# Four cross-attention layers: masked scores computed two units ahead, division moved in front of the masked maxima

### What does this kernel compute?

```python
# second layer: 32 heads of 8, 8 key heads, b=16, l=s=128
q = hidden_state @ Wq + bq
k = encoder_hidden_state @ Wk + bk
v = encoder_hidden_state @ Wv + bv
...
scores = jnp.einsum('bkgld,bksd->bkgls', q, k) * scale
scores = scores + encoder_attention_mask[:, :, None, :, :]
attn = jax.nn.softmax(scores, axis=-1)
out = jnp.einsum('bkgls,bksd->bkgld', attn, v)
...
out = out @ Wo + bo
x = out + hidden_state
mu = jnp.mean(x, axis=-1, keepdims=True)
var = jnp.mean(jnp.square(x - mu), axis=-1, keepdims=True)
return (x - mu) * jax.lax.rsqrt(var + EPS) * gamma + beta
```

### What was edited?

In the second layer TensorE computes the scores for the maxima of unit n+2 in the place of unit n, after the first side steps and the transposition of the outputs, and before it transposes unit n's scores; before, it computed those of unit n+1 at the start. VectorE in the place of unit n does the first side steps, divides for unit n-2, and takes the maxima of unit n+2; before, it took the maxima of unit n+1 first. The subtractions of unit n+1 stand where they stood. The clamping of the mask (MK) is placed no later than four places before an iteration's end. The other layers keep their order, apart from how the banks of `ps_d` are counted where layers meet. The core of the diff:

```diff
+AHEAD_ITERS = tuple(range(GROUPS, 2 * GROUPS))
...
-        found[at].append(key)
+        found[min(at, places - 4) if key[0] == "MK" else at].append(key)
...
+        def ahead(n):
+            return 2 if n < N and units[n][0] in AHEAD_ITERS else 1
...
# TensorE
                 for n in range(N + 2):
-                    if n < N and not is_masked(n):
+                    if n < N and not is_masked(n) and ahead(n) == 1:
                         turn_maxima(n)
-                    if n + 1 < N:
+                    if n + 1 < N and ahead(n + 1) == 1:
                         for f in range(2):
                             scores_for_maxima(n + 1, f)
+                    for key in beside[n, 0] if n < N else ():
+                        side_step(key)
+                    if n >= 2 and ahead(n) == 2:
+                        turn_outputs(n - 2)
+                    if n + 1 < N and ahead(n + 1) == 2 and not is_masked(n + 1):
+                        turn_maxima(n + 1)
+                    if n + 2 < N and ahead(n + 2) == 2:
+                        for f in range(2):
+                            scores_for_maxima(n + 2, f)
                     if n < N:
-                        for key in beside[n, 0]:
-                            side_step(key)
                         if is_masked(n):
                             turn_scores(n)
                         else:
                             scores_less_maxima(n)
-                    if n >= 2:
+                    if n >= 2 and ahead(n) == 1:
                         turn_outputs(n - 2)
                     if 1 <= n <= N:
                         weighted_values(n - 1)
...
# VectorE
-                    if n + 1 < N:
+                    if n + 1 < N and ahead(n + 1) == 1:
                         maxima(n + 1)
-                    for h in range(2):
-                        if h == 1 and n >= 2:
-                            divide(n - 2)
-                        for key in beside[n, h] if n < N else ():
-                            side_step(key)
+                    for key in beside[n, 0] if n < N else ():
+                        side_step(key)
+                    if n + 2 < N and ahead(n + 2) == 2 and not is_masked(n + 2):
+                        maxima(n + 2)
+                    if n >= 2:
+                        divide(n - 2)
+                    if n + 2 < N and ahead(n + 2) == 2 and is_masked(n + 2):
+                        maxima(n + 2)
+                    for key in beside[n, 1] if n < N else ():
+                        side_step(key)
```

More of the change, by code:

```diff
@@ L302, in is_masked @@
             return 0 <= n < N and layer_of(units[n][0]).float_mask
-        att_uses = []
+        def ahead(n):
+            return 2 if n < N and units[n][0] in AHEAD_ITERS else 1
+        att_uses = [[("MT", 0)]] if ahead(0) == 2 else []
         for n in range(N + 2):
[L306 to L309, removed]
+            outputs = [("OT", n - 2)] if n >= 2 else []
+            if n < N and not is_masked(n) and ahead(n) == 1:
+                att_uses.append([("MT", n)])
+            turned = [("MT", n + 1)] if n + 1 < N and ahead(n + 1) == 2 and not is_masked(n + 1) else []
+            if ahead(n) == 2:
+                att_uses += [outputs + turned] if outputs or turned else []
+            else:
+                att_uses += [use for use in (turned, outputs) if use]
+            if 1 <= n <= N:
+                att_uses.append([("PV", n - 1)])
+        att_use_of = {key: n for n, use in enumerate(att_uses) for key in use}
         halves = [(n, f) for n in range(N) for f in range(2)]
@@ L880, in att_take @@
                     n = att_use_of[key]
-                    if n >= 2:
-                        kind, u = att_uses[n - 2]
-                        g = {"MT": mt_out, "PV": pv_out, "OT": ot_out}[kind]
-                        pe.wait_ge(g.sem, g.at(u))
+                    if n >= 2 and att_uses[n][0] == key:
+                        for kind, u in att_uses[n - 2]:
+                            g = {"MT": mt_out, "PV": pv_out, "OT": ot_out}[kind]
+                            pe.wait_ge(g.sem, g.at(u))
                     return att_bank(key)
@@ L910, in turn_maxima @@
                     d = att_take(("MT", n))
-                    nc.tensor.transpose(d[:, 0:64].bitcast(BF16), m_parts[:, n % 2, :], ident_b[:]).then_inc(
+                    nc.tensor.transpose(d[:, 256:320].bitcast(BF16), m_parts[:, n % 2, :], ident_b[:]).then_inc(
                         *mt_full.rise(n))
@@ L1123, in load_residual, with keep_maxima @@
                         *residual_loaded[i % 2].rise(i))
+                def keep_maxima(n):
+                    act.wait_ge(mt_full.sem, mt_full.at(n))
+                    nc.scalar.activation(m_rows[:, n % 2, :], att_bank(("MT", n))[:, 256:320].bitcast(BF16),
+                                         ACT.Copy).then_inc(*mt_out.rise(n))
                 def maxima_less_scores(n):
@@ L1149, in _ @@
                 for n in range(N + 1):
[L1150 to L1153, removed]
+                    if n < N and not is_masked(n) and ahead(n) == 1:
+                        keep_maxima(n)
                     if n < N:
@@ L1156, in _ @@
                             side_step(key)
+                        if n + 1 < N and ahead(n + 1) == 2 and not is_masked(n + 1):
+                            keep_maxima(n + 1)
                         for f in range(2):
@@ L1400, in divide @@
                     dve.wait_ge(ot_full.sem, ot_full.at(n))
+                    for kind, u in att_uses[att_use_of["OT", n]][1:]:
+                        dve.wait_ge(mt_out.sem, mt_out.at(u))
                     d = att_bank(("OT", n))[:, 0:U * 32].rearrange("p (h e) -> p h e", e=32)
```

### What does the profiler show before the change?

The page is one execution under the profiler, slowest core; times in us unless marked ns, Lnnn a source line. Parts: engine busy times, 40 slices in busy tenths (PEclk is TensorE's granted clock), DMA queues, the critical chain, the costliest instruction groups (busy, mean ns, idle before and its releaser), DMA issues.

```text
span 1183.4 us, 29206 instructions
## 1 busy us (share of the span) xinstructions
PE 966.2 (82%) x10976; PEld 840.6 (71%) x10976; DVE 755.9 (64%) x2901; ACT 614.4 (52%) x1483; POOL 483.8 (41%) x437
## 2 busy tenths in 40 slices
PE   3766787787789988888888878998888888888986
PEld 3655776677678876666766657877777777777775
DVE  7564655554566776677676766566666665557863
ACT  2353445434466776777664445445355455445443
POOL 3263344433454655566452333323243343433320
PEclk8797998989999998999999999999999999999998
DMA  5983344514441354453466446335265323528761
GB/s 145 217 206 72 87 118 100 127 63 98 97 86 51 77 128 106 99 113 93 91 167 141 112 107 153 91 89 146 66 149 108 85 69 81 114 71 196 170 133 46
DMA packets 117547, 132.22 MB, mean 112 GB/s; under 512 B 15760, under 2 KB 103840, under 8 KB 111648
## 3 DMA queue, kind: packets, MB, share of 16 engines
q1 hardware_dynamic: 92608, 107.52, 38.5%
q10 hardware_dynamic: 24800, 22.81, 8.2%
HBM read 91.76 MB, written 38.54 MB: 110 GB/s over the span
## 4 chain that ended last, share of the span: by engine, by line
PE 52%; DVE 19%; ACT 12%; issue 6%; POOL 5%; DMA 4%; SPq 1%; ACTq 0%; DVEq 0%; POOLq 0%
PE ps_s L753 28%; PE ps_d L954 5%; PE ps_b L925 4%; PE ps_b L927 3%; PE ps_a L902 3%; DVE m_neg L1382 3%; ACT parts L1068 3%; PE ps_s L767 3%; DMA q_parts<-parts 3%; PE ps_b L936 3%; DVE t L1282 2%; PE ps_d L964 2%; ACT t L1016 2%; ACT t L1084 2%; ACT L1089 2%
## 5 line engine op out<-in xcount | busy, mean ns | idle before, releaser
L1159 ACT ACTIVATE probs<-ps_b 128x512 f32<-128x512 f32 x384 | 211.8, 596 | 164.2 <-PE ps_b L927 132.2
L1382 DVE TENSOR_REDUCE m_neg<-ps_a 128x4 f32<-128x512 f32 (+1 forms) x256 | 164.3, 683 | 44.8 <-PE ps_a L902 44.7
L925 PE MATMUL ps_b<-stacks 97*128 97x128 bf16 x1024 | 143.4, 230 | 40.9 <-ACT m_rows L1152 40.9
L1518 POOL TENSOR_TENSOR parts<-t,parts 128x512 bf16<-128x512 f32 x72 | 82.9, 1151 | 195.6 <-DVE parts L1292 195.6
L927 PE MATMUL ps_b<-m_rows,select 128*128 128x128 bf16 x1024 | 142.6, 229 | 0.0
L925 PEld LDWEIGHTS ps_b<-stacks 97*128 97x128 bf16 x1024 | 102.5, 103 | 54.8 <-ACT m_rows L1152 51.2
L902 PE MATMUL ps_a<-stacks 97*128 97x128 bf16 (+1 forms) x1280 | 124.3, 236 | 20.8 <-DVE m_neg L1372 15.0
L954 PE MATMUL ps_d<-probs,values 128*32 128x128 f32 x3072 | 131.5, 292 | 0.0
L902 PEld LDWEIGHTS ps_a<-stacks 97*128 97x128 bf16 x1280 | 85.4, 100 | 35.9 <-DVE m_neg L1372 18.8
L927 PEld LDWEIGHTS ps_b<-m_rows,select 128*128 128x128 bf16 x1024 | 105.5, 103 | 0.3
L954 PEld LDWEIGHTS ps_d<-probs,values 128*32 128x32 f32 x3072 | 76.3, 114 | 32.6 <-issue 24.3
(11 more groups left out here) (180 smaller groups left out, 2893.7 us busy)
## 6 DMA issues: line engine op xcount, KB each, us to landing
q_parts<-parts SPq DMA_DIRECT2D x32, 384.0 KB, 3.1
k_parts<-parts SPq DMA_DIRECT2D x32, 384.0 KB, 2.8
stacks<-q_parts SPq DMA_DIRECT2D x32, 384.0 KB
stacks<-k_parts SPq DMA_DIRECT2D x96, 128.0 KB
stacks<-k_parts SPq DMA_DIRECT2D x32, 384.0 KB
stacks<-q_parts SPq DMA_DIRECT2D x32, 256.0 KB
x_in<-x_after ACTq DMA_DIRECT2D x24, 256.0 KB, 9.8
x_tok<-x_after ACTq DMA_DIRECT2D x24, 256.0 KB, 3.0
```

The source lines that it names most:

```text
L925: nc.tensor.matmul(to, k_stack(i)[0:ROWS, k, (h0 + u) // layer.group, cut], q_stack(i)[0:ROWS, h0 + u, cut], start=True, stop=False)
L1159: nc.scalar.activation(probs[:, (2 * n + f) % 4, :], ps_b[f][:], ACT.Exp, scale=-1.0 if is_masked(n) and f else 1.0).then_inc(*b_out.rise( ...
L1382: nc.vector.tensor_reduce(out=m_neg[:, p, f * (U // 2):(f + 1) * (U // 2)], in_=ps_a[f][:].rearrange("p (h k) -> p h k", h=U // 2), axis=A ...
L1518: nc.gpsimd.tensor_tensor(out=parts[n % 2][0:rows_n, 2, 0:tiles, :], in0=temp(key)[0:rows_n, 0:tiles, :], in1=parts[n % 2][0:rows_n, 1, 0: ...
```

### What were the times without the change?

| what | value |
|---|---|
| median of 3 runs | 1182.06 us |
| the profiled execution's own time | 1185.22 us |
| its span in the trace | 1183.4 us |
| busy over the span: PE, DVE, ACT, POOL | 966.2, 755.9, 614.4, 483.8 us |
| masked maxima (L1372), first to last | 329.9 to 618.6 us |
| busy in 400 to 450 us: PE, DVE, ACT, POOL | 44.30, 36.71, 37.55, 30.57 us |
| the same in 500 to 550 us | 40.33, 37.81, 37.30, 30.39 us |
| granted TensorE clock in these two stretches | 0.97, 0.93 |

### What was predicted before the run?

The prediction took the second layer to be bound by hand-overs, with no engine full. Removing 16.5 us plus a third of 15.0 us and giving back about 9 us made 12 us less: 1170 us, range 1154 to 1187 us.

### Faster or slower?

Slower: a run takes 1.1% more time than it did.

The changed kernel took 1197.21 us (median of 11 runs, 1187.76 to 1202.96) against 1181.99 us before (median of 11, 1176.92 to 1186.72). The ratio is 1.0112 with a 95% interval of 1.0081 to 1.0143: slower by 0.8 to 1.4%, where 1170 us was forecast.

A forecast was written before the change was run, and what follows sets the result against it.

The forecast's parts named there:

- the new ring: Second layer, two buffers for shifted scores: maxima 1.9 us, transposes 1.0, scores and signals about 0.6; 3.5 us, under 4.5.
- about 9 us: Second layer: time given back in units where VectorE's side work is long and at the layer's two ends.
- VectorE's new order: Second layer: side work, division, maxima, side work now follows TensorE's order, so TensorE's 15.0 us of waiting goes partly.
- ScalarE's waits for the maxima, 16.5 us: Second layer, ahead of subtractions: 9.7 + 6.8 us should almost vanish, as maxima were finished one unit earlier; counted as removed.
- A third of TensorE's 15.0 us of waiting for the maxima: Second layer, ahead of the scores: a third of TensorE's 15.0 us of waiting counted as removed.
- Nothing is added to any engine but waits: Second layer: the change was said to give no engine more work, only waits.
- The way to the other side: VectorE, held until transposes, delays scores and next transposes: 0.2 us in each of 64 units, 1195 us; slower by over 0.5%: 0.18.

### Why was the prediction wrong?

**The main cause.** As far as the runs show it, it lies in the orders of two engines together. TensorE now computes scores two units ahead in front of the transposes, and these scores wait for the maxima of the unit before them (one pair of `ps_a` banks holds them). VectorE now takes those maxima behind its first side steps and the division; before, the maxima that a unit's transposes waited for stood in front of both. So VectorE's side steps hold the transposes, and with them the exponentials. It shows in the units in which TensorE has no side work, two in each plain iteration: they ran in 2.39 and 2.71 us before and took 4.59 and 4.03 us after. In the one of 4.03 us the transposes that free the buffer ended at 455.37 us, VectorE's side steps and division ran without a pause until 456.18, and only then did the maxima start. In four plain iterations these eight units took 33.1 us against 20.4, while the other 24 took 103.1 against 112.5: in these two profiles the change won 9.4 us and paid 12.7 for it.

Two edits separate this from the missing third buffer. With a third buffer for the masked scores the unit still took 4.03 us, and with the scores behind the transposes the two were back at 2.39 and 2.94. And with VectorE's second side steps also moved in front of the maxima the kernel took 1283.7 us, 86 us over the changed kernel's 1197.2. What this cause counts for in the whole time is less clear. With the scores behind the transposes the kernel took 1190.3 us, its ratio to before 1.008 against the change's 1.0112, as the longer units lost what they had won (the 24 took 112.4 us in its profile). The third buffer took 1188.9 us, 1.0066. Each gives back roughly 4 to 5 us of the 13 us that the ratio gives, with intervals that overlap the change's.

**The step that failed.** The prediction held the new ring (transposes, maxima two units on, scores, next transposes) to be 3.5 us long, "under the unit's 4.5 us", and gave back about 9 us for units in which VectorE's side work is long and for the layer's ends. The size of the bare ring was right: 3.27 us in a unit where the transposes alone held the maxima (2.97 with a third buffer), which is nearly the 3.19 us before. The path was wrong in two ways. VectorE's new order (side work, division, maxima) was counted as a gain, as it follows TensorE's; it is what made the maxima late. And the ring was held against an average unit of 4.5 us, while units last from 2.4 to over 11 us: the short ones, where nothing covers the delay, lost 12.7 us in four of the eight iterations alone. Against that, 16.5 us and a third of 15.0 us were taken as won.

**ScalarE's waits for the maxima, 16.5 us, should vanish and be won.** They vanished and were not won. ScalarE's wait for the transposes rose from 31.6 to 62.3 us: it was released sooner at one place to stand longer at the next, because TensorE reached its transposes late.

**A third of TensorE's 15.0 us of waiting for the maxima should go.** It became 17.1 us, in 43 pieces of at most 0.5 us in place of 17 of up to 2.7.

**"Nothing is added to any engine but waits".** True of the work (2901 VectorE and 10976 TensorE instructions in both), but only one new wait was counted. TensorE also waits 10.9 us for the copy `o_t` and 5.8 us for a division ahead of the outputs' transposition, and a norm that a side step makes is late behind the maxima: at the layer's entry VectorE ends the maxima of a second-layer unit at 337.1 us and only then the norm for which TensorE stood 2.5 us. These two lines of the changed kernel's timeline show it:

```profile
337.03 0.73 DVE L1250 TENSOR_SCALAR norm<-x_tok,moments_p,rstd_p 128x256 f32<-128x256 f32 x2
...
337.82 0.66 PE L783 MATMUL ps_s<-ident,norm 128*128 128x128 f32 x4 [2.50 <-DVE norm L1250]
```

Such waits follow from engines that take their steps in a fixed order. The Trainium skill, page "PSUM — Partial Sum Buffer", section "Engine vs sequencer instructions", says that the queues of ScalarE, VectorE and GpSimd are strictly first in, first out and that matmuls start and complete in program order. The traces agree: the norm's input was ready at 333.15 us and it ran at 337.03, behind the maxima.

**The way to the other side** named in the prediction, VectorE held until the transposes and the scores behind it holding the next ones, is near to what came, and its 1195 us near to the 1197.2 measured. But the nearness of the number is luck. It was priced at 0.2 us in every unit, while some units took 1.3 to 2.2 us more and others less; and VectorE is held by the transposes in only 23 of 64 units (23.5 us), in the short ones by its own side steps.

**What stays open.** With either the third buffer or the scores behind the transposes, 7 to 8 us over before remain by the medians. It is not the waits for `o_t` and the division: with both steps put back behind, the kernel took 1197.5 us, and 1194.8 us together with the third buffer. It is not the earlier clamping of the mask (alone 1181.7 us beside 1184.9). It is not that one of the two edits leaves what the other mends: both together took 1192.4 us. With the third buffer alone the short units are still at 4 us, which can be its rest. With the scores behind, the likely holder is another ring, that of the subtractions, which ScalarE does only behind the copy of the previous outputs: ScalarE waited 24.5 us for the product that the copy needs (14.2 before) and TensorE 15.3 us for GpSimd's subtractions (3.4 before). With scores, outputs and division all behind the transposes these waits grew to 40.8 us and, for all subtractions, 43.5 us (18.1 before), and the kernel took 1201.1 us. In the changed kernel ScalarE's wait is 3.7 us, so this ring does not hold it there. With the new order in six of eight iterations only, 1189.6 us, the interval of the ratio (0.9982 to 1.0069) is too wide to say where the rest is paid. Two kernels that would tell more were not run: the change with the maxima first in VectorE's order, ahead of the side steps, and the change with the subtractions moved too.

### What carries over to other kernels?

When work is moved a step ahead, write down the ring of waits that it closes, through buffers and through each engine's order, with everything that stands in front of each of its steps, side work included. Hold its length against the shortest stretches of the loop, not the mean: a delay hurts where nothing covers it. A lead of one unit is no lead if the engine that makes the input now takes it later in its own order. A wait that vanishes is only won if what its engine waits for next is already there. And before a buffer is named as the cause, look at what the engine did just before it started: idle and released by the buffer, or busy with something else.

### What did the runs show of the hardware?

The granted TensorE clock fell in the stage where TensorE waited more. With VectorE's second side steps also in front of the maxima TensorE was busy 292 us of 376 and the granted clock was 0.82 in that window, so in a good part of it the clock was at 1.2 GHz, the lower of its two levels; in the kernel before, TensorE was busy 246.8 of 290 us and the clock was 0.95. In the stage that is 138 us at the lower level against 34. TensorE's listed waits grew by 39 us over the changed kernel (87.1 against 47.7 us), but the stage by 82 us; that the slower clock makes up the rest is argued from these numbers, not shown by a run.

The time of one kernel also follows the clock from run to run: in the runs of the kernel before, a granted clock of 0.948 went with 1172.2 to 1177.1 us and one of 0.934 with 1185.0 to 1189.0 us. That is about 1% between runs of one kernel, more than the third buffer gave back.
